# A graph network on one core: ScalarE's order in the edge stage, and blanking transfers begun by other engines

### Which function is being tuned?

```python
x = x + _L0_gnn_ref(_layernorm(x, axis=-1), edge_attr_3, ...)   # edge layer, below
x = x + _L0_ffn_ref(_layernorm(x, axis=-1)[None], ...)[0]       # logarithmic linear layer ("lns")
x = x + _L1_gnn_ref(_layernorm(x, axis=-1), Wq, bq, ..., src, dst)  # attention over edges ("qkv", "attend")
x = x + _L1_ffn_ref(_layernorm(x, axis=-1)[None], ...)[0]       # two of eight experts ("tail", "experts")

# the edge layer, for every edge
r = edge_vector / (norm(edge_vector) + 1e-12); sh1 = SQ3 * r
h0, h1 = _lin(*_fctp(s0, s1, sh1, t1_00, t1_11, t1_01, t1_10), lh0, lh1)   # s0, s1: source node's row
act = softmax(concat([leaky_relu(h0) @ lsc * INV_MUL, zeros(192)]))
o0, o1 = _fctp(h0, h1, sh1, t2_00, t2_11, t2_01, t2_10)
agg = segment_sum(act * concat([o0, o1]), dst)
```

### Which lines change?

In the edge stage ScalarE's `vectors` comes ahead of `weighted`, and inside `vectors` the products u times r come ahead of the scaled vectors. A new count, `free_ok`, is raised behind the products, and TensorE's next `products` waits for it in place of `uv_ok`. The eight blanking transfers leave ScalarE's queue: SyncE issues three of them in `lns` behind its loads, GpSimd issues five in `qkv` with a count of their own.

```diff
@@ -511,11 +511,11 @@
                 e.activation(root[:, :], var[:, :], ACT.Sqrt).then_inc(sq, 1)
 
 
-def blank_rows(e, d, k, a, b):
+def blank_rows(e, d, k, a, b, sem="zeroed"):
     rows = d["xg"].rearrange("(n p) c -> p n c", p=P)
     w = XR // ZC
     for c in range(a, b):
-        e.dma_start(rows[:, c * w:(c + 1) * w, :], k["zeros"][:, :].unsqueeze(1).to_broadcast([P, w, XW])).then_inc(k["zeroed"], 16)
+        e.dma_start(rows[:, c * w:(c + 1) * w, :], k["zeros"][:, :].unsqueeze(1).to_broadcast([P, w, XW])).then_inc(k[sem], 16)
 
 
 def nodes0(nc, d, k):
@@ -650,6 +650,7 @@
         nm_ok, ex_ok, z_ok, rz_ok, enr_ok, rr_ok, o0_ok, uv_ok, ud_ok, m0_ok = (S(n) for n in (
             "nm_ok", "ex_ok", "z_ok", "rz_ok", "enr_ok", "rr_ok", "o0_ok", "uv_ok", "ud_ok", "m0_ok"))
         hot_ok, sum_ps, acc_ok, w_ok = (S(n) for n in ("hot_ok", "sum_ps", "acc_ok", "w_ok"))
+        free_ok = S("free_ok")
         acc = k["acc0"]
         four = lambda t: t[:, 0:GT * P].rearrange("p (t c) -> p t c", t=GT)
 
@@ -817,7 +818,7 @@
 
                 def products(g, b):
                     wait(e, ud_ok, g)
-                    wait(e, uv_ok, g)
+                    wait(e, free_ok, g)
                     for t in range(GT):
                         x = e.matmul(ps_p[:, t * P:(t + 1) * P], XT[:, b % 2, t * P:(t + 1) * P], k["WO"][:, :],
                                      start=True, stop=True)
@@ -883,14 +884,15 @@
 
                 def vectors(g, b):
 
-                    e.wait_ge(enr_ok, g + 1)
-                    for t in range(GT):
-                        e.activation(ring[:, b * GT + t, D:RW], G[:, b % GB, t, 256:448], ACT.Identity, scale=enr[:, t:t + 1])
                     e.wait_ge(rr_ok, g + 1)
                     e.wait_ge(ud_ok, g + 1)
                     for t in range(UA):
                         for c in range(3):
                             x = e.activation(slot_v(b)[:, t, c, :], four(ps_p)[:, t, 64:128], ACT.Identity, scale=rr[:, t, c:c + 1])
+                    x.then_inc(free_ok, 1)
+                    e.wait_ge(enr_ok, g + 1)
+                    for t in range(GT):
+                        x = e.activation(ring[:, b * GT + t, D:RW], G[:, b % GB, t, 256:448], ACT.Identity, scale=enr[:, t:t + 1])
                     x.then_inc(uv_ok, 1)
 
                 def body(it, last=False):
@@ -902,8 +904,8 @@
                         exps(g)
                         if not end:
                             hidden(g + 1, (b + 1) % UN)
+                        vectors(g, b)
                         weighted(g)
-                        vectors(g, b)
                 inputs(0, 0)
                 hidden(0, 0)
                 body(0)
@@ -943,6 +945,10 @@
                 e.dma_start(bias[:, :], d["lns_b"].to_broadcast([P, D])).then_inc(loaded, 16)
                 e.dma_start(k["wqkv"][:, :, :], d["wqkv"].rearrange("(c p) n -> p c n", p=P)).then_inc(k["qkv_in"], 16)
                 e.dma_start(k["bqkv"][:, :], d["bqkv"].to_broadcast([P, 768])).then_inc(k["qkv_in"], 16)
+                e.wait_ge(loaded, 32)
+                e.wait_ge(k["qkv_in"], 32)
+                e.wait_ge(k["blank"], 3)
+                blank_rows(e, d, k, 0, 3)
 
             @block.gpsimd
             def _(e):
@@ -1025,8 +1031,6 @@
             @block.scalar
             def _(e):
                 e.wait_ge(loaded, 32)
-                e.wait_ge(k["blank"], 3)
-                blank_rows(e, d, k, 0, ZC)
                 e.activation(wabs[:, :, :], w[:, :, :], ACT.Abs).then_inc(wabs_ok, 1)
                 e.activation(ws[:, :, :], w[:, :, :], ACT.Sign).then_inc(ws_ok, 1)
 
@@ -1074,7 +1078,12 @@
                 for j in range(4):
                     e.wait_ge(stored[j], 16 * len(range(j, NT, 4)))
                 e.wait_ge(kept, 16)
-                e.wait_ge(k["zeroed"], 16 * ZC)
+                e.wait_ge(k["zeroed"], 16 * 3)
+                e.wait_ge(k["zeroed_more"], 16 * (ZC - 3))
+
+            @block.gpsimd
+            def _(e):
+                blank_rows(e, d, k, 3, ZC, "zeroed_more")
 
             @block.vector
             def _(e):
@@ -1993,7 +2003,7 @@
 def build(nc, d):
     with ExitStack() as ctx:
         m = Mem(nc, ctx, "k")
-        k = {"zeroed": m.sem("zeroed")}
+        k = {"zeroed": m.sem("zeroed"), "zeroed_more": m.sem("zeroed_more")}
         for name, shape, dt in (("X", [P, NT, D], F32), ("iota", [P, 512], F32), ("ident", [P, P], F32),
                                 ("src_i", [P, ET], I32),
                                 ("walk_n", [1, 512], I32), ("walk_slot", [1, 512], I32), ("src_s", [P, 512], I32), ("key", [P, 512], F32),
```

### What does the profiler show before the change?

How to read it: one execution, slowest core, us unless ns; L and a number is a source line. 1 busy time by engine, 2 the same in 40 slices (tenths; PEclk the granted TensorE clock), 3 DMA queues, 4 the chain that set the end, 5 groups by cost and what they waited for, 6 DMA issues and landing times. The chain is left out here.

```text
span 2263.6 us, 37164 instructions
## 1 busy us (share of the span) xinstructions
PE 1714.9 (76%) x8640; PEld 1336.2 (59%) x8641; DVE 1591.0 (70%) x3887; ACT 1108.1 (49%) x3875; POOL 1192.9 (53%) x1221
## 2 busy tenths in 40 slices
PE   1668888988898988307787888888888875519997
PEld 1557777777777777304355555555555552419997
DVE  4638988888898898607457899889888996632222
ACT  0228878877887888004124444444444431613443
POOL 0037878777787785000007666666666650453444
PEclk9558999999999999758798999899999995559999
DMA  2135545544454553194227555555555552427885
GB/s 84 52 128 146 148 137 145 147 134 140 136 148 133 149 149 92 56 321 137 94 100 205 167 165 162 154 162 167 159 159 154 167 157 74 152 93 198 215 210 129
DMA packets 154290, 329.46 MB, mean 146 GB/s; under 512 B 20811, under 2 KB 78444, under 8 KB 153990
## 3 DMA queue, kind: packets, MB, share of 16 engines
q0 software_dynamic: 76384, 228.92, 36.2%
q1 hardware_dynamic: 49862, 70.98, 9.8%
q10 hardware_dynamic: 27872, 27.71, 4.2%
HBM read 267.62 MB, written 61.00 MB: 145 GB/s over the span
## 5 line engine op out<-in xcount | busy, mean ns | idle before, releaser
L1272 POOL DMA_INDIRECT att_G<-vq,k_src_s x424 | 451.3, 1064 | 316.9 <-PE att_ps_a L1434 114.7
L673 POOL DMA_INDIRECT edges_G<-tab,k_src_i x400 | 407.0, 1018 | 239.8 <-SPq L656 130.2
L1434 PE MATMUL att_ps_a<-att_G,k_X 128*128 128x264 f32 x848 | 288.7, 462 | 98.6 <-DVE att_G L1347 62.2
L1434 PEld LDWEIGHTS att_ps_a<-att_G,k_X 128*128 128x128 f32 x848 | 150.3, 205 | 212.0 <-DVE l_acc L1356 115.6
L793 PE MATMUL edges_ps_a<-edges_ring,edges_hot 128*128 x848 | 255.9, 384 | 0.3 <-DVE l_acc L747 0.3
L1470 ACT ACTIVATE att_hotT<-att_ps_t 128x512 f32<-128x512 f32 x106 | 63.3, 597 | 331.5 <-PE att_ps_t L1387 331.5
L1356 DVE TENSOR_TENSOR l_acc<-l_acc,att_ps_a 128x264 f32 x424 | 179.7, 424 | 59.8 <-DVE l_acc L1356 36.7
L1395 PE MATMUL att_ps_k<-l_K,att_hotT 128*128 x848 | 214.4, 399 | 0.0
L794 PE MATMUL edges_ps_a<-edges_ring,edges_hot 128*128 x848 | 208.4, 328 | 0.0
L747 DVE TENSOR_TENSOR l_acc<-l_acc,edges_ps_a 128x256 f32 x424 | 175.3, 414 | 28.0 <-DVE l_acc L747 21.1
L793 PEld LDWEIGHTS edges_ps_a<-edges_ring,edges_hot 128*128 128x128 f32 x848 | 154.9, 193 | 51.4 <-issue 51.4
(11 more groups left out here) (363 smaller groups left out, 3726.8 us busy)
## 6 DMA issues: line engine op xcount, KB each, us to landing
l_acc<-in_W SPq DMA_DIRECT2D x56, 512.0 KB, 3.9
xg<-l_acc ACTq DMA_DIRECT2D x8, 3354.0 KB, 28.3
l_acc<-xg SPq DMA_DIRECT2D x56, 129.0 KB, 3.8
att_G<-vq,k_src_s POOLq DMA_INDIRECT x424, 3.6
tab<-nodes_row SPq DMA_DIRECT2D x25, 256.0 KB, 2.0
edges_G<-tab,k_src_i POOLq DMA_INDIRECT x400, 3.6
vq<-qkv_row SPq DMA_DIRECT2D x25, 256.0 KB, 2.0
l_W<-in_W SPq DMA_DIRECT2D x1, 4096.0 KB
```

The source lines that it names most:

```text
L673: e.indirect_dma_start(out=G[:, b, j, :], out_offset=None, in_=d["tab0"], in_offset=bass.IndirectOffsetOnAxis(ap=cols(k["src_i"], g * GT + ...
L1272: e.indirect_dma_start(out=G[:, (g % NB) * GT + j, :], out_offset=None, in_=d["vq"], in_offset=bass.IndirectOffsetOnAxis(ap=k["src_s"][:, ...
L1434: e.matmul(ps_a[s % 2][:, 0:A], hot[:, g % 12, j, :], G[:, (g % NB) * GT + j, 0:A], start=True, stop=True).then_inc(sum_ps, 1)
```

### How fast was the old version?

| what | value |
|---|---|
| time, median of 3 | 2267.23 us (2265.45 to 2268.51) |
| profiled execution: its own time, its span | 2265.36 us, 2263.6 us |
| busy, of the span | TensorE (PE) 1714.9 us, VectorE (DVE) 1591.0, GpSimd (POOL) 1192.9, ScalarE (ACT) 1108.1 |
| edge stage, 217 to 931 us | PE 626.38, DVE 616.20, ACT 562.46, POOL 528.50 us busy of 714 |
| 959 to 1039 us | PE 8.84, DVE 5.85, ACT 5.59, POOL 1.51 us busy of 80; DMA at 319 GB/s |

### What was predicted before the run?

The prediction took a ScalarE-VectorE loop to pace the edge stage and to lengthen: 2267 + 290 (edge loop) - 55 (blanking), about 2500 us, range 2440 to 2560; slower 0.94.

### Did it help?

The edit cost 9.3% of the run time.

The kernel takes 2479.45 us (median of 4, 2478.8 to 2481.23) against 2267.87 us before: 1.0933 times as long, interval 1.0914 to 1.0952. The profiled execution took 2479.38 us, its span is 2477.7 us, 214.1 us more than before.

What follows compares the result with a forecast made beforehand.

Steps and rivals of the forecast that it cites:

- The edge term: Edge stage: the ScalarE-VectorE loop lengthens by 2.9 us a turn; a hundred turns give +290 us.
- the serial turn: Edge stage, one loop turn from `scalar_part` to the next with ScalarE's work behind `turned`: 10.2 us, before 7.14.
- the seams: Edge stage: some overlap between successive pieces of a turn, for which growth was taken as 2.9 us a turn.
- the ring: Edge stage: the loop between ScalarE and VectorE said to set the pace, 7.14 us a turn before, lengthened by the change.
- TensorE's earlier release: Edge stage: releasing TensorE's products earlier does not shorten the loop, since its work is not on this chain.
- The blanking term: `lns` and `qkv`: moving eight transfers off ScalarE's queue saves 72 us, 15 to 20 taken back; net -55 us.
- two reasons for the later end: `qkv`: GpSimd's five transfers add traffic beside the stores; if GpSimd issues more slowly than ScalarE, the stage ends later.

### Why was the prediction right?

The forecast was 2500 us, 2440 to 2560, and slower; the kernel takes 2479.45 us, 1.0933 times the time before.

**The main cause.** In the edge stage, ScalarE's scaled vectors and its division used to run while VectorE worked from the weights to `turned`; ScalarE's products had to wait for `turned` anyway. The change puts all of it behind that wait, the division last; VectorE's `scalar_part` waits for the division, `largest` stands behind `scalar_part`, and the next group's exponentials wait for `largest`. A turn becomes serial: 10.03 us on average instead of 7.38, and 99 times 2.64 is 262 us of the 266 that the stage took longer. Of a turn's 2.65 us, by the means over 98 turns, 2.20 lie in ScalarE's row from the products to the next input copy (`XT`) and 0.68 in the wait of the exponentials behind it; the stretch from the weights to the products got 0.26 us shorter. With this part of the change alone the kernel takes 2543.95 us, 270 more than before on that chip. The division put last and nothing else costs 136 us; the scaled vectors put behind the products cost 134 on top. With `scalar_part` moved behind `largest`, which cuts the way from the division to the exponentials and leaves ScalarE's order as changed, about 93 of these 270 us come back (2452.53 us; 175 over the kernel before on that chip).

**The edge term was a little too large: +290 forecast, 266 measured.** The step that was off is the size of the serial turn: 10.2 us by starts and lengths in one turn, of which the forecast, with something off for the seams, took 2.9 us as the growth of a turn. The steps of a steady turn after the change add up to 9.75, and on average a turn grew by 2.64. The forecast took 3.90 us from the weights to the products from one turn of the kernel before; the neighbouring turn there had 3.45, and after the change it is 3.45 to 3.55 nearly throughout. The long one held a longer one-hot instruction of VectorE, 1.24 us where the neighbour's took 0.68, beside a GpSimd addition that had just begun (timeline of the kernel before):

```profile
601.77 0.68 DVE L617 TENSOR_TENSOR edges_hot<-k_iota,k_dstep 128x512 f32<-128x512 f32 x1
...
608.29 0.74 POOL L663 TENSOR_TENSOR edges_xs<-edges_xm 128x256 f32<-128x256 f32 x1
...
608.35 1.24 DVE L617 TENSOR_TENSOR edges_hot<-k_iota,k_dstep 128x512 f32<-128x512 f32 x1
```

After the change all 106 of them take 0.68 to 0.69 us, which is part of why the ring grew by less than the row. Against these 24 us stand 6.9 between the attention's first gather and the experts that the forecast did not have; that the total is only 21 us off is to that extent luck.

**TensorE's earlier release is worth nothing**, as forecast: with the release taken back the edge part stays at its time, 2545.68 against 2543.95 us (on two chips, 1.1162 and 1.1187 times the kernel before). TensorE's granted clock in the stage fell from a mean of 0.95 to 0.84 (its levels are 2.4 and 1.2 GHz, so it spent more of the stage at the lower), but little waits for it: ScalarE's `HT` waited 37.1 us for TensorE before, as its list of waits from 217 us to the end of the stage shows:

```profile
ACT edges_HT L864 <- PE edges_ps_h L808: 37.1, 81, 2.1
```

After the change this wait is not on the list from 217 us on (over the whole stage it is 3.3 us where it was 44.6), and VectorE's adds wait 6.3 us for TensorE where it was 5.9.

**The blanking term was right: -55 forecast, -58 in the traces.** `lns` starts 72.5 us earlier, because ScalarE no longer stands behind its own transfers, and `qkv` ends 14.3 us later (forecast 15 to 20), because VectorE stands 14.8 us until a row store has landed, while 16.8 MB of blank rows move. The forecast named two reasons for the later end, more traffic and GpSimd perhaps issuing more slowly than ScalarE; the second did not occur, since GpSimd began four of its five transfers in 6.08 us. That the row stores were late behind the store of `xs`, which landed after 28.5 us instead of 10.9 on the same queue, is read from the trace; no run changed that order. With this part alone the kernel takes 2207.91 us, 0.9717 of the time before (0.969 to 0.9744), 66 us less by the medians on that chip. The Trainium skill ("DMA: Bandwidth & Descriptors", Issuing engines are not separate DMA queues) says that beginning transfers from several engines only saves the sequencer's time for beginning them, which it calls usually small. The first half agrees; here that time was 72 us for eight transfers of 28.3 us from issue to landing (median), which is not small, and the measurement decides.

**What a reading of the idle time would have missed.** After the change VectorE's idle time ahead of `scalar_part`, 291 us, names the division alone. But the division put last by itself cost 136 us, not 270; the other half is the scaled vectors, which stand ahead of it in ScalarE's row and are named by no wait. A wait names what came last, not all that had to come before it.

**Left open.** From the first gather of the attention to the experts the changed kernel took 6.9 us longer. With the blanking part alone the same stretch is 1.5 us longer than before, with the edge part alone 4.0; the cause was not looked for.

### What carries over to other kernels?

Before an engine's work is reordered, look for the wait that covers it: work that runs while the engine would wait for another one anyway is free, and put behind that wait it costs about its length each turn (here 2.20 us for 2.53 us of work), plus whatever the other engine has queued behind its result (here 0.68). Prices of such moves don't simply add: the same move of the scaled vectors cost 37 us beside an early division, where other steps of the ring got shorter, and 134 us where the division was last and they did not. Where an engine begins large transfers ahead of work that others wait for, the time for which they hold it is the cost (here 72 us), and an engine that is idle there can take them; the traffic comes along with them (here 14 us).

### What did the runs show of the hardware?

- A VectorE instruction on 12 numbers a partition (`rr`) took about 0.16 us alone and about 0.69 beside a GpSimd addition. With ScalarE's scaled vectors moved and the division left early, `rr` and the one-hot matrices took 61 us less of VectorE's time over the stage, and the first of the weights 9 us more.
- GpSimd began four transfers of 3354 KB in 6.08 us and the fifth 57 us later; ScalarE's queue had been held 72.43 us by eight. GpSimd's transfers ran in packets of about 4,050 bytes (17.17 MB in 4,240 packets, from 1296 to 1389 us), ScalarE's in packets of about 1,030 (26.12 MB in 25,421 packets, from 940 to 1039 us of the kernel before). Queues by packets, MB and share, of the kernel after and then before, in these stretches:

```profile
q0 software_dynamic: 4240, 17.17, 54.5%
```

```profile
q10 hardware_dynamic: 25421, 26.12, 90.2%
```
